# Decoder layer on one core: routed expert blocks send their rows to the tokens, and the last shared chunk runs behind the blocks

**Profiler page.** How to read it: one execution, slowest core, us unless ns; L and a number is a source line. 1 busy time by engine, 2 the same in 40 slices (tenths; PEclk the granted TensorE clock), 3 DMA queues, 4 the chain that set the end, 5 groups by cost and what they waited for, 6 DMA issues and landing times. The chain is left out here.

```text
span 1035.9 us, 17922 instructions
## 1 busy us (share of the span) xinstructions
PE 873.1 (84%) x5526; PEld 709.6 (69%) x5526; DVE 698.1 (67%) x1544; ACT 456.0 (44%) x1007; POOL 598.2 (58%) x753
## 2 busy tenths in 40 slices
PE   0759999999999999999999999696878988999600
PEld 0437888888888888888888888584556767777400
DVE  4867788888888878888888888355345554333243
ACT  2314555554555555555545555354254333444302
POOL 2647877888787788778778878243044330000174
PEclk9888999999999999999999999899888789999855
DMA  8351011101101110110110031170011112322133
GB/s 307 162 174 51 25 33 56 51 5 56 56 3 53 56 51 5 56 54 2 56 56 28 28 132 37 54 225 1 1 41 41 41 49 69 93 93 92 59 120 111
DMA packets 57999, 69.41 MB, mean 67 GB/s; under 512 B 6071, under 2 KB 52711, under 8 KB 57063
## 3 DMA queue, kind: packets, MB, share of 16 engines
q1 hardware_dynamic: 51734, 59.10, 17.3%
q0 software_dynamic: 3136, 8.40, 2.6%
q10 hardware_dynamic: 3088, 1.40, 0.5%
HBM read 37.57 MB, written 31.33 MB: 67 GB/s over the span
## 5 line engine op out<-in xcount | busy, mean ns | idle before, releaser
L614 PE MATMUL psum<-w_split,x_parts 128*128 128x512 f32 x1152 | 301.8, 407 | 4.7 <-PEq L190 4.4
L614 PEld LDWEIGHTS psum<-w_split,x_parts 128*128 128x128 f32 x1152 | 211.1, 192 | 45.8 <-issue 4.6
L866 POOL TENSOR_TENSOR arena<-arena,rot_s 128x256 f32<-128x256 f32 x128 | 156.7, 1244 | 71.3 <-issue 38.7
L742 ACT ACTIVATE arena<-arena 128x1024 f32<-128x1024 f32 x64 | 67.8, 1060 | 132.7 <-DVE arena L826 132.7
L877 POOL TENSOR_TENSOR stats<-stats 128x8 f32<-128x8 f32 x64 | 123.0, 1922 | 5.0
L881 POOL TENSOR_TENSOR arena<-arena,stats 128x1024 f32<-128x1024 f32 x64 | 122.3, 1911 | 5.0
L642 PE MATMUL psum<-wo,arena 128*128 128x256 f32 x512 | 122.9, 383 | 1.4 <-ACT arena L737 1.4
L1946 POOL DMA_INDIRECT arena<-routed_rows,rot_s x32 | 30.5, 952 | 139.2 <-DMA routed_rows<-arena 130.1
L642 PEld LDWEIGHTS psum<-wo,arena 128*128 128x128 f32 x512 | 93.2, 192 | 12.1 <-ACT arena L737 1.8
L722 ACT ACTIVATE arena<-psum 64x128 f32<-64x128 f32 x256 | 69.4, 271 | 69.8 <-PE psum L659 67.4
L831 DVE TENSOR_TENSOR arena<-arena,rot_c 128x1024 f32<-128x1024 f32 x64 | 78.4, 1224 | 8.5
(11 more groups left out here) (268 smaller groups left out, 1682.7 us busy)
## 6 DMA issues: line engine op xcount, KB each, us to landing
routed_rows<-wds_raw SPq DMA_DIRECT2D x17, 1024.0 KB, 4.8
arena<-routed_rows SPq DMA_DIRECT2D x39, 128.0 KB, 2.0
routed_rows<-arena SPq DMA_DIRECT2D x39, 128.0 KB, 1.7
x<-in_x SPq DMA_DIRECT2D x1, 2048.0 KB, 7.8
arena<-in_Wq SPq DMA_DIRECT2D x1, 2048.0 KB, 16.1
wo<-in_Wo SPq DMA_DIRECT2D x1, 2048.0 KB, 24.1
arena<-in_Wlk SPq DMA_DIRECT2D x1, 2048.0 KB, 28.9
qk_bias<-in_Wlv SPq DMA_DIRECT2D x1, 2048.0 KB, 15.2
```

What stands on the lines that cost most here:

```text
L614: last = nc.tensor.matmul(bank[:, :], xs[:, k, :], w_split[:, i, part, k, g * GW:(g + 1) * GW], start=n == 0, stop=n == 5)
L742: nc.scalar.activation(squares, qk_b, ACT.Square).then_inc(squared, 1)
L866: last = nc.gpsimd.tensor_tensor(halves(part[:, i]), halves(src[:, i, :, 0:ROT])[:, :, ::-1, :], mem["rot_s"][:, i, :].rearrange("p (a b) ...
```

**Old kernel.**

| what | value |
|---|---|
| median of 3 runs | 1036.09 us (1034.56 to 1036.63) |
| the profiled execution, its time and its span | 1037.77 us, 1035.9 us |
| granted TensorE clock, mean of the span | 0.934 |
| busy: PE, DVE, ACT, POOL | 84%, 67%, 44%, 58% |
| indirect gathers on POOL (line 1946) | 32, 30.5 us busy |

**Computes.**

```python
x = _layernorm(x + _L0_attn_ref(...), axis=-1)
x = _layernorm(x + _L0_xattn_ref(x, ctx, ctx, ...), axis=-1)
x = _layernorm(x + _L0_ffn_ref(x, ...), axis=-1)

def _L0_ffn_ref(x, Wr, Wg, Wu, Wd, Wsg, Wsu, Wsd):
    sg = silu(jnp.einsum('bsd,fd->bsf', x, Wsg))
    su = jnp.einsum('bsd,fd->bsf', x, Wsu)
    shared_out = jnp.einsum('bsf,df->bsd', sg * su, Wsd)
    scores = jax.nn.softmax(jnp.einsum('bsd,ed->bse', x, Wr), axis=-1)
    topk_scores, topk_idx = jax.lax.top_k(scores, 2)
    w_full = jnp.sum(jax.nn.one_hot(topk_idx, E) * topk_scores[..., None], axis=-2)
    g = silu(jnp.einsum('bsd,efd->bsef', x, Wg))
    u = jnp.einsum('bsd,efd->bsef', x, Wu)
    out_e = jnp.einsum('bsef,edf->bsed', g * u, Wd)
    return jnp.einsum('bsed,bse->bsd', out_e, w_full) + shared_out
```

**Modification.**

- A row of x1 and of routed_rows gets two more numbers: the router's weight, and a number that says which row of a new array y_rows (first choices, then second choices, in the order of the tokens) the result goes to. GpSimd writes them before each indirect DMA; the row of a second choice waits until the one of the first choice has landed.
- ScalarE multiplies a block's result by the row's weight as it copies it from PSUM, and GpSimd sends the block's rows to y_rows with one indirect DMA a block. The stores of SyncE and the 32 gathers are gone; SyncE fetches two rows for each token with plain DMAs of 512 KB, two a chunk.
- VectorE adds the fetched rows of a chunk with two plain additions of 128x1024.
- TensorE reads the 39 expert numbers into registers once ahead of the blocks, where it read the number twice in each block.
- The first stage is reordered so that chunks 0 and 1, and 2 and 3, go through the norm steps in pairs; place(3), layout and the shared expert's chunks 0 to 2 stand ahead of the blocks, and the shared expert's chunk 3 stands behind the blocks on TensorE, ScalarE and VectorE, with combine(0) to combine(2) between its steps.

```diff
@@ -121,7 +122,10 @@
             "w_parts": sb("w_parts", [P, CT], BF16),
             "wds_raw": sb("wds_raw", [P, 2, D]),
         }
-        routed_rows = nc.dram_tensor("routed_rows", (ROWS, D), F32, kind="Internal").ap()
+        routed_rows = nc.dram_tensor("routed_rows", (ROWS, XD), F32, kind="Internal").ap()
+        y_rows = nc.dram_tensor("y_rows", (2 * TOK + ROWS, D), F32, kind="Internal").ap()
+        mem["x1"] = mem["x1_row"][:, :, 0:D]
+        mem["x1_flat"] = mem["x1_row"][:, :, :].rearrange("p t d -> p (t d)")[:, 0:TILES * D]
         psum = ctx.enter_context(nc.psum_tensor("psum", [P, 8 * 512], F32))
         banks = [psum[:, i * 512:(i + 1) * 512] for i in range(8)]
 
...
@@ -1281,25 +1291,31 @@
         @block.sync
         def _(sp):
             def load(b):
-                wait(sp, xs_turned, b - XS + 1)
+                wait(sp, ys_ready, b - XS + 1)
                 r = sp.value_load(row_of[0:1, b:b + 1], min_val=0, max_val=ROWS - P)
                 sp.dma_start(xs[b % XS], routed_rows[bass.ds(r, P), :]).then_inc(xs_loaded[b % XS], 16)
 
-            def store(b):
-                r = sp.value_load(row_of[0:1, b:b + 1], min_val=0, max_val=ROWS - P)
-                sp.wait_ge(ys_ready, b + 1)
-                sp.dma_start(routed_rows[bass.ds(r, P), :], ys[b % YS]).then_inc(ys_stored[b % YS], 16)
-
             sp.wait_ge(placed, 2)
             for f in range(CHUNKS):
-                sp.wait_ge(scattered[f], 16 * 2 * CH)
-            for b in range(NBLK + XS - 1):
-                if b < NBLK:
-                    load(b)
-                if b >= XS - 1:
-                    store(b - XS + 1)
+                sp.wait_ge(scattered[f], 16 * CH)
+            for b in range(NBLK):
+                load(b)
+            for i in range(YS):
+                sp.wait_ge(y_sent[i], 16 * -(-(NBLK - i) // YS))
+
+            def fetch(q):
+
+                wait(sp, both_in, q - 1)
+                for k in range(2):
+                    sp.dma_start(tok(got[q % 2][k]), y_rows[k * TOK + q * CT:k * TOK + (q + 1) * CT, :]
+                                 .rearrange("(t p) d -> p t d", p=P)).then_inc(got_loaded[q % 2][k], 16)
+
+            fetch(0)
+            fetch(1)
             o = out.rearrange("(c p) d -> p c d", p=P)
             for q in range(CHUNKS):
+                if q + 2 < CHUNKS:
+                    fetch(q + 2)
                 sp.wait_ge(t_normed, q + 1)
                 sp.dma_start(o[:, q * CH:(q + 1) * CH, :], four(x1, q)).then_inc(stored, 16)
             sp.wait_ge(stored, 16 * CHUNKS)
...
+            def shared_half(f, i, w, bk, done):
+
+                n, cols, m = srows(i), slice(NE * EF + i * P, NE * EF + i * P + srows(i)), 0
+                for k in range(KD):
+                    for src, p in ((x2_hi, 0), (x2_lo, 0), (x2_hi, 1)):
+                        last = nc.tensor.matmul(bk[0:n, :], gu[:, w, p, k, cols], src[:, k, :], start=m == 0, stop=m == 5)
+                        m += 1
+                last.then_inc(done, 1)
+
+            def shared_gate(f, i):
+
                 if i == 0:
                     pe.wait_ge(split, f + 1)
                     if f == 0:
-                        pe.wait_ge(gate_stored, CHUNKS)
-                for w, bk, free, done in ((0, b_g, silued, g_ready), (1, b_u, gated, u_ready)):
-                    wait(pe, free, SFT * f + i)
-                    m = 0
-                    for k in range(KD):
-                        for src, p in ((x2_hi, 0), (x2_lo, 0), (x2_hi, 1)):
-                            last = nc.tensor.matmul(bk[0:n, :], gu[:, w, p, k, cols], src[:, k, :], start=m == 0, stop=m == 5)
-                            m += 1
-                    last.then_inc(done, 1)
+                        pe.wait_ge(gate_stored, CHUNKS - 1)
+                wait(pe, silued, SFT * f + i)
+                shared_half(f, i, 0, b_g, g_ready)
+
+            def shared_up(f, i):
+
+                wait(pe, gated, SFT * f + i)
+                shared_half(f, i, 1, b_u, u_ready)
...
+                    if f == CHUNKS - 1:
+                        pe.wait_ge(ys_ready, NBLK)
...
             retain(0)
+            retain(1)
             gate(0)
-            retain(1)
+            gate(1)
             turn_n(0)
-            gate(1)
+            gate(2)
+            turn_n(1)
             mix(0)
-            turn_n(1)
-            gate(2)
+            mix(1)
+            gate(3)
             turn_x2(0)
-            mix(1)
             route(0)
-            gate(3)
+            shared_gate(0, 0)
+            turn_x2(1)
+            shared_up(0, 0)
+            route(1)
             count(0)
-            for f in (2, 3):
-                s = f - 2
-                retain(f)
-                shared(s, 0)
-                turn_x2(f - 1)
-                shared(s, 1)
-                route(f - 1)
-                turn_n(f)
-                shared_down(s, 0)
-                mix(f)
-                shared(s, 2)
-                count(f - 1)
-                shared_down(s, 1)
-                shared_down(s, 2)
-            shared(2, 0)
+            shared_gate(0, 1)
+            shared_up(0, 1)
+            retain(2)
+            shared_down(0, 0)
+            count(1)
+            shared_gate(0, 2)
+            retain(3)
+            turn_n(2)
+            shared_up(0, 2)
+            mix(2)
+            turn_n(3)
+            shared_down(0, 1)
+            mix(3)
+            turn_x2(2)
+            shared_gate(1, 0)
+            route(2)
+            shared_up(1, 0)
+            shared_gate(1, 1)
+            shared_down(0, 2)
+            count(2)
             turn_x2(3)
-            shared(2, 1)
             route(3)
+            shared_up(1, 1)
+            shared_gate(1, 2)
+            shared_up(1, 2)
+            count(3)
+            shared_down(1, 0)
+            total()
+            shared_gate(2, 0)
+            shared_down(1, 1)
+            shared_gate(2, 1)
+            shared_up(2, 0)
+            shared_down(1, 2)
+            shared_up(2, 1)
+            shared_gate(2, 2)
             shared_down(2, 0)
-            shared(2, 2)
-            count(3)
-            total()
+            shared_up(2, 2)
             shared_down(2, 1)
             shared_down(2, 2)
-            shared(3, 0)
-            shared(3, 1)
-            shared_down(3, 0)
-            shared(3, 2)
-            shared_down(3, 1)
-            shared_down(3, 2)
...
             def up(b):
 
-                e = pe.value_load(expert_of[0:1, b:b + 1], min_val=0, max_val=NE - 1)
+                e = expert[b]
...
             pe.wait_ge(placed, 2)
+            expert = [pe.value_load(expert_of[0:1, b:b + 1], min_val=0, max_val=NE - 1) for b in range(NBLK)]
...
+            f = CHUNKS - 1
+            shared_gate(f, 0)
+            shared_up(f, 0)
+            shared_gate(f, 1)
+            shared_up(f, 1)
+            shared_down(f, 0)
+            shared_gate(f, 2)
+            shared_up(f, 2)
+            shared_down(f, 1)
+            shared_down(f, 2)
...
-                    act.wait_ge(ys_stored[b % YS], 16 * (b // YS))
-                nc.scalar.activation(ys[b % YS], b_y[b % 2], ACT.Copy).then_inc(ys_ready, 1)
+                    act.wait_ge(y_sent[b % YS], 16 * (b // YS))
+                nc.scalar.activation(ys[b % YS], b_y[b % 2], ACT.Identity, scale=xs[b % XS][:, D + 1:D + 2]).then_inc(ys_ready, 1)
...
+            for i in range(SFT):
+                silu(CHUNKS - 1, i)
+                hid_up(CHUNKS - 1, i)
...
+                nc.vector.tensor_tensor(row_at[:, b:b + 1], xs[b % XS][:, D:D + 1], trash[:, b:b + 1], ALU.add).then_inc(row_made, 1)
...
-            for q in range(CHUNKS):
-                mine = range(q * CH, (q + 1) * CH)
-                for t in mine:
-                    dve.wait_ge(got_loaded[t % YG], 16 * 2 * (t // YG + 1))
-                    last = nc.vector.scalar_tensor_tensor(out=x1[:, t, :], in0=got[t % YG][0], scalar=weight[:, 0, t:t + 1],
-                                                          in1=x1[:, t, :], op0=ALU.mult, op1=ALU.add)
-                last.then_inc(first_in, 1)
-                dve.wait_ge(first_in, q + 1)
-                for t in mine:
-                    last = nc.vector.scalar_tensor_tensor(out=x1[:, t, :], in0=got[t % YG][1], scalar=weight[:, 1, t:t + 1],
-                                                          in1=x1[:, t, :], op0=ALU.mult, op1=ALU.add)
-                last.then_inc(both_in, 1)
-                dve.wait_ge(both_in, q + 1)
+            def combine(q):
+
+                dve.wait_ge(evicted, q + 1)
+                for k, done in ((0, first_in), (1, both_in)):
+                    dve.wait_ge(got_loaded[q % 2][k], 16 * (q // 2 + 1))
+                    nc.vector.tensor_tensor(four(x1, q), four(x1, q), tok(got[q % 2][k]), ALU.add).then_inc(done, 1)
+                    dve.wait_ge(done, q + 1)
                 wait(dve, t_normed, q - 1)
```

(296 more changed lines are left out.)

19 lines of the change are left out of this document (8 added, 11 removed).

**Effect.** New time over old: 0.9307, so faster.

The kernel after takes 964.22 us (median of 4 runs, 960.78 to 968.13) against 1035.89 us before (median of 4 runs, one more than in the table above): a ratio of 0.9307, with a 95% interval of 0.9267 to 0.9346. The gain is 72 us where 49 us were forecast.

The account below looks back on a forecast made before the run. The prediction took three stages to bound the kernel: GpSimd's tail, the stage before the blocks and the blocks. Gains of 21, 24 (16 for the shared chunk, 8 for the order) and 4 us sum to 49, giving 987 us, range 968 to 1008.

Parts of the forecast that it names:

- The last shared chunk behind the blocks: Shared expert's last chunk, 16 us on the path ahead of the blocks, would run beside sends and fetches behind them.
- Chunks in pairs: Ahead of the blocks, TensorE idles 29 of 153 us; the new order fills perhaps 8 us.
- Expert numbers in registers: In the blocks, 8.9 us of TensorE's idle time is issue; one early read adds a few microseconds; 4 us net gain.
- The tail: Behind the blocks, sends replace the 32 gathers and VectorE bounds at about 4.7 us a chunk: about 40 us, 21 gone.
- Row copies behind the pairs: GpSimd's longer row copying for chunk 3, some 15 us behind place(3), should hide under shared chunk 2.
- The way to end slower: Row copies and sends stall each block 1.6 us, the tail's shared chunk gives back the rest: near 1045 us; slower 0.03.

**Why the prediction was too small: the order of the chunks was priced at 8 us and gave 29.**

The main cause of the measured gain is the first stage of the feed-forward part, which went from 154.0 to 111.0 us: 43 of the 69.7 us between the two traces. Two parts of the change make it: the last shared chunk moved away (15 us) and the chunks taken in pairs (29 us). The forecast of the whole, 49 us, was too small because of the second: it stood at 8 us in the sum.

- **The last shared chunk behind the blocks: right.** It was read as 16 us on the path, given back at a small price behind the blocks. With it alone ahead of the blocks again the kernel took 981.0 us against 964.2 us, and the first stage 126.4 against 111.0 us; the tail was 2.2 us shorter then (35.1 against 37.3), which is what the chunk costs behind the blocks.
- **Chunks in pairs: the term that failed.** The prediction said that TensorE idles 29 us in the 153 us ahead of the blocks, and that "the new order fills perhaps 8". With the old order alone put back, the kernel took 993.7 us, 29 us more than after, and its first stage 139.6 us against 111.0 us. So the order is worth about 28.6 us of that stage. Of these 20.6 us are idle time of TensorE (30.0 against 9.4 us). The other 8.0 us are busy time of the same 489 matmuls (109.6 against 101.6 us), at a granted clock of 0.85 with the old order and 0.91 with the new one; busy time times granted clock is 93 and 92 us, which puts the 8 us down to the clock. The prediction had the 29 us in its hand and took a quarter of it without looking at which waits made it up; and it did not see that TensorE's own work would shrink too. The idle time with the old order was all waits of one chunk's step for VectorE or ScalarE (norm, rank, low parts of the split, 30.1 us in seven groups of the waits view), with another chunk's work standing behind it in the list. When the lists alternate between two chunks, much of that work is there to be done: 9.4 us of waits are left.
- **The clock, as rows show it.** The granted clock has two levels, 1.2 and 2.4 GHz (0.5 and 1.00 in the rows). Before, the first stage ran at a mean of 0.86 and the blocks at 1.00. After the 23.7 us without a matmul, the first blocks ran below full clock (0.59 granted from 840 to 850 us): six matmuls of the first product took 2.12 us there and 1.21 us later. Which waits in the first stage took the clock down is not shown; only that the busy time fell as the idle time did.
- **Expert numbers in registers: near in size by luck, as two large terms cancel.** The prediction took 4 us net: some issue time gone from the blocks, a few microseconds for one early read of the 39 numbers. The trace shows -24.6 us in the blocks (113.0 to 88.4) and +23.7 us of idle TensorE ahead of them, 0.9 us net. With two reads in each block put back alone the kernel took 969.3 us, 5 us more than after, though the intervals of the two ratios overlap. Both guesses behind the 4 us were several times too small: the profile's 8.9 us of "issue" idle ahead of the first product was taken for the whole price of the reads. It is only what was left of it as idle time. The rest sat inside what the rows count as TensorE's busy time: 101.9 us busy for 620 matmuls before, 87.7 us for 627 after, although the clock was 1.00 before and 0.96 after (and 104.2 us for 627 in the kernel after with the two reads alone put back). One read takes 0.61 us of the queue where 39 stand in a row (23.65 / 39). With one read in each block the 39 blocks took 92.1 us and the kernel 946.0 us; with two, 118.2 us. So the first read in a block costs 3.7 us in all and the second 26.1 us. That a read hides while matmuls are queued, and the second finds too few of them, fits these times; it was not tested by moving a read. The Trainium skill, Perfetto Trace Analysis, section Sequencer Loop, says that an engine's sequencer pushes engine instructions into a queue and runs control instructions itself. If a read of a register is one of these, the traces agree, in so far as one read in each block of 2.1 us of matmuls costs 0.1 us a block and not 0.61.
- **The tail: right.** Sends in the blocks in place of 32 gathers behind them, two additions of 1.24 us a chunk, and plain fetches: about 40 us was forecast, 37.3 us measured (from the last block's result on; the forecast counted from about 3 us earlier), 21.7 us gained where 21 were forecast. From the start of the last send's transfer to the second addition of the first chunk, 937.1 - 929.4 = 7.7 us of it passed, close to the 9 us forecast until the first fetch; a chunk took 4.5 us of VectorE where 4.7 were forecast. The 39 sends wait for their blocks and hold up none of them. No run undid this part alone; the forecast sum and the trace agree, and the 59.0 us of before stand in both traces of that kernel.
- **Row copies behind the pairs: hidden, as said, or nearly.** The last copy to routed_rows was issued at 810.0 us and SyncE's first load at 813.6 us, ahead of the end of the first stage at 816.8 us. With one read a block and no gap, TensorE waited 0.4 us for a load of rows at the first blocks.
- **Ahead of the feed-forward part: not forecast, and open.** After begins it 4.1 us earlier than before. A second trace of before began it at 708.1 us, and after with its four variants at 701.9 to 705.8 us. From one group of twelve matmuls early in attention (at 125 to 129 us) to this point, both traces of before took 581.1 and 582.4 us, and after and two of its variants 577.0 to 579.2 us. Whether that is the change or the chip, no run shows.
- **The way to end slower did not come about.** It had row copies and sends hold up each block by 1.6 us, for a time near 1045 us (39 x 1.6 = 62 us on 987 us is 1049 us already). The blocks and the gap ahead of them took 112.1 us where the blocks had taken 113.0, and TensorE was granted the full clock for the last shared chunk's work (1.00 from 926 to 946 us).

With 8 us replaced by 28.6 us and 4 us by 0.9 us the forecast sum is 66 us, and the time 970 us; the rest is of the size of the open 4 us.

**What to carry to other kernels.**

Where an engine idles between dependent steps of one chunk, ask of each wait whether other work stands behind it in that engine's list: if it does, and nothing but the order keeps it from running, count most of the idle time as gain (20.6 of 30.0 us here), and some busy time with it where the granted clock is below full. An "issue" idle is only what a late queue left visible: compare the busy time of a block with the same matmuls run back to back before pricing what holds the queue. Reading a value into a register once where it is first needed, and keeping it for later uses, beat both reading it at each use (969.3 us) and reading all of them ahead (964.2 us), at 946.0 us.

**What the runs showed of the hardware that was not expected.**

- A read of one number from SBUF into a register of TensorE's queue takes 0.61 us when 39 stand in a row (23.65 us), and TensorE stands still meanwhile. One in each block of 16 matmuls and transposes cost 0.1 us a block, two cost 0.76 us a block ((118.2 - 88.4) / 39).
- TensorE's busy time overstates its work where the queue issues late: with two reads a block put back alone 118.2 us of blocks showed 104.2 us busy, and with the reads ahead of them the same blocks ended in 88.4 us.
- An indirect send of 128 rows of 1 KB took GpSimd 0.96 us and landed 3.3 us after its issue (median of 39; 2.4 us at the least), and 39 of them ran beside 39 loads while TensorE was busy for 87.65 of 88.40 us.
